# U spread over the heads by transfers from SBUF to SBUF instead of matmuls, new values begun with a transpose, all items in another order

## The chip, the cores and the metric

The kernel runs on one core of a Trainium2 chip. The metric is the device time of the whole program in microseconds. TensorE (PE) multiplies matrices into PSUM, VectorE (DVE) and ScalarE (ACT) work on PSUM and SBUF, GpSimd (POOL) on SBUF alone, and SyncE (SP) issues transfers. Each engine runs its own program in order; they meet through semaphores. PEld is the loading of PE's stationary operand.

## The reference

One transformer block on x of 16 sequences x 512 tokens x 128 channels, all in float32:

```
x = x + attn(layernorm(x))        # 16 heads of 8; a delta rule over chunks, with a running mean of its state
x = x + moe(layernorm(x))         # 8 experts of 176, the best 2 per token, and a shared expert of 352

attn: k, q, v = short_conv(x @ W.T + b)   (4 taps);  beta = sigmoid(...);  k, q normalised per head;  v = silu(v)
  per chunk:  U = inv(I + tril(beta K K^T)) (beta V - beta K W)
              O = Q W_avg * a + Q W * c + (T * Q K^T) U
              W = W + K^T U;   W_avg = c1 W_avg + c2 W + K^T (U w)
  out: O * rsqrt(mean(O^2)) * rms_w, then @ Wout.T + bout
```

## The kernel before

The work comes in 16 steps; one step is 128 tokens of four sequences (four steps to a sequence, four groups of sequences). A step has four sub-blocks j = 0 to 3 of 32 tokens, and each sub-block two halves h = 0, 1 of 16 tokens, in which the triangular system has been solved ahead of the recurrence.

All engines follow one list of 167 items, ORDER, made from the table PLACES: an item with place p stands at p modulo 167 and belongs to the step that began p // 167 periods earlier. So each period of the loop does the projections and the solve of one step, the recurrence of the step before, and the FFN of the one before that (its last parts a period later). An engine walks through the list and does its share of each item; where it has none, it passes on. The items that matter here:

- **prep** (PE): transpose of x, projections k, q, v, beta (three matmuls each), norms, two scales, eight Gram products.
- **conv** (DVE, L850 and L853): four taps over k, q, v. **cross** (POOL) and **solve** (DVE, L888 and L890): the triangular systems.
- **u(j,h)** (PE L461, L466, ACT L682): new values. A matmul of X against minus the identity, then, per sequence, a matmul with the state Wm added to it; ACT copies the rows of the half h into Uh.
- **w(j,h)** (PE L476, DVE L904): the state W in PSUM gets the half's share; DVE spreads it into Wm by heads. The DVE part waits for outputs of j - 1.
- **usum(j)** (POOL L1105, L1107): UF = both halves of Uh, and UZ = UF times a weight. **Z(j)**: the state of the running mean.
- **S(j)** (PE L449, DVE L898): scores into ST. **stage** and **keys** prepare the operands.
- **rep(j)** (PE L491, DVE L918): four matmuls copy UF, for each of the four sequences, to all rows of its 32 tokens in ps_b, and DVE multiplies by a mask into UX, so that each block of 32 rows holds the heads of its own place and zeros elsewhere.
- **O(j)** (PE L501, L504, L508, ACT L688): outputs, from Wm, the running mean and ST times UX.
- **osquare, osum, onorm, oT, xout, ln2, xn2**: norm of O, output projection, residual, second layernorm.
- **ffn**: x2T, logits, fifteen pairs gate(k), up(k) (PE L393 to L395, three matmuls each; ACT L735 silu; DVE L997 product into hid), then twelve parts "down" (PE L563, L564, L568; ACT L729; POOL L1114 to L1118), through three PSUM banks in turn.

PSUM bank ps_b is used by S, rep and O of one j in turn. UX also holds the squares of o at the end of a step. SP has a program of its own: it issues the loads of x two steps ahead and the stores when the sums are done.

Of the kernel before, what the change touches and what calls it, by code (L numbers as in the profile page):

```python
# [55 lines left out]

class Step:
# [31 lines left out]
def per(items, who):  # L89
# [6 lines left out]
        solve=(105, 110, 117, 119, 121, 122, 123, 125, 129, 133, 134, 140, 141, 144, 145, 148, 149, 152, 153, 154,  # L96
        159, 160, 161, 162, 164, 167, 169, 173, 174, 175),
        xout=(335,),
        ffn=(360, 365, 368, 371, 376, 378, 379, 380, 382, 385, 386, 389, 394, 395, 397, 398, 406, 409, 412, 413, 416,
        423, 425, 428, 440, 442, 445, 446, 458, 460, 461, 465, 466, 473, 477, 485, 489, 491, 492, 500, 504, 506, 511,  # L100
        514, 515),
        ln1=(4,),
        xn1=(9,),
        carry=(11,),
        u0=(179, 203, 248, 287),
        ln2=(349,),
        w0=(183, 210, 253, 295),
        prep=(17, 22, 27, 30, 38, 53, 69, 74, 85, 90, 98, 100, 104, 109, 113, 115),
        xn2=(352,),
        S=(186, 216, 250, 303),  # L110
        u1=(187, 221, 260, 302),
        Z=(217, 238, 268, 355),
        keys=(138, 190, 234, 269),
        usum=(191, 202, 251, 297),
        w1=(192, 240, 262, 330),
        rep=(195, 229, 266, 309),
        stage=(137, 196, 207, 285),
        conv=(32, 39, 41, 47),
        O=(200, 244, 281, 313),
        mix=(56,),  # L120
        cross=(57, 59, 65, 66, 68, 70, 76, 80, 87, 88, 96, 97, 103, 107, 116),
        inverse=(58,),
        route=(426,),
        osquare=(314,),
        osum=(317,),
        onorm=(323,),
        oT=(332,),
# [16 lines left out]
def steps(eng, body):  # L144
# [10 lines left out]
    with eng.Fori(SEGS, STEPS - 1, SEGS) as t:  # L155
        for s in range(SEGS):
            body(Step(t, s), s, ORDER)
# [17 lines left out]
def delta_rule_moe_block(nc, x, consts, split, weights, out):  # L175
    with ExitStack() as ctx:
# [6 lines left out]
        def sem(name):  # L183
            return ctx.enter_context(nc.semaphore(name))
# [70 lines left out]
        osq = UX.rearrange("p b d -> p (b d)")  # L255
# [30 lines left out]
        y_out = [sem(f"y_out{u}") for u in range(2)]  # L286
        split_in, w_high_in, weights_split = sem("split_in"), sem("w_high_in"), sem("weights_split")
# [10 lines left out]
        s_sb, w_sb, ux_sb, z_sb, o_summed, o_normed, x1_ready = (  # L298
# [53 lines left out]
        def _(sp):  # L352
            for s in y_out:
                sp.sem_inc(s, 16)
# [862 lines left out]
```

## Time and profile before

| | |
|---|---|
| median of 3 runs | 1476.96 us (1474.71 to 1478.28) |
| the profiled execution | 1472.02 us, span 1470.2 us |
| PE busy | 1311.3 us, 89% of the span |
| PEld busy | 993.9 us, 68% |
| DVE busy | 1149.2 us, 78% |
| ACT busy | 768.1 us, 52% |
| POOL busy | 860.9 us, 59% |
| DMA | 16.28 MB in all, mean 11 GB/s |
| mean granted TensorE clock | 0.981 |

The span is the time from the first to the last instruction; the time of a run has a little more around it. A busy PE is one with a matmul in flight; matmuls overlap, so the start of the next one tells more than the duration. A row of the timeline gives the start, the duration, the engine, the line, what is written from what, and how many instructions of a kind followed each other; in square brackets stand the idle time ahead of it and what ended it. The rows that the prediction uses stand below.

### The profile page before, as it was taken

The numbers are of one execution on the slowest core, as the hardware profiler recorded it, in microseconds if no ns is written. First come the engines' busy times: TensorE is split into PE (matmuls) and PEld (weight loads), VectorE is DVE, ScalarE is ACT, GpSimd is POOL, SyncE is SP. The second block draws the span as 40 slices with busy tenths as digits, with TensorE's granted clock in tenths as the row PEclk, the third lists the DMA queues.
The fourth block names the chain that finished last, engine by engine and source line by source line (L and its number), as shares of the span: only waits on it lengthen the run. The fifth ranks groups of instructions, "written<-read, shape, count | busy, mean of one in ns | idle before, by whom it ended". The sixth has DMA issues, their size and how long they took to land.

```text
span 1470.2 us, 44281 instructions
## 1 busy us (share of the span) xinstructions
PE 1311.3 (89%) x16560; PEld 993.9 (68%) x16560; DVE 1149.2 (78%) x2202; ACT 768.1 (52%) x1829; POOL 860.9 (59%) x1332
## 2 busy tenths in 40 slices
PE   2537699999999999999999999999999999999987
PEld 1123568677776868677686867777686777768776
DVE  4475879798897979798797979888797988977542
ACT  3223355656465555656465565645555565645354
POOL 0417366574756757474676657475674747567233
PEclk9998699999999999999999999999999999999999
DMA  3000000000000000000000000000000000000000
GB/s 155 0 8 2 1 2 2 16 2 17 2 17 2 17 2 2 16 3 19 2 16 2 2 16 2 17 2 19 2 16 2 2 17 2 10 2 9 2 8 8
DMA packets 5409, 16.28 MB, mean 11 GB/s; under 512 B 576, under 2 KB 576, under 8 KB 4800
## 3 DMA queue, kind: packets, MB, share of 16 engines
q1 hardware_dynamic: 5184, 13.28, 2.5%
q8 instruction: 141, 2.31, 0.7%
q14 instruction: 84, 0.69, 0.2%
HBM read 9.09 MB, written 4.19 MB: 9 GB/s over the span
## 4 chain that ended last, share of the span: by engine, by line
PE 39%; DVE 31%; issue 19%; ACT 6%; POOL 3%; DVEq 1%; ACTq 0%; POOLq 0%
DVE X L890 9%; DVE tmp L888 8%; PE ps_prep L432 6%; PE ps_f L393 6%; PE ps_f L395 4%; PE ps_f L394 4%; DVE cv L853 3%; PE ps_b L491 2%; PE ps_f L563 2%; PE ps_prep L427 2%; PE ps_f L564 2%; DVE xn L820 2%; DVE x2n L820 2%; DVE hid L997 2%; PE ps_w L476 1%
## 5 line engine op out<-in xcount | busy, mean ns | idle before, releaser
L997 DVE TENSOR_TENSOR hid<-silu,ps_f 128x512 f32<-128x512 f32 x240 | 164.2, 685 | 123.8 <-PE ps_f L395 96.8
L1105 POOL TENSOR_TENSOR UF<-Uh 128x128 f32<-128x128 f32 x64 | 36.8, 575 | 379.0 <-ACT Uh L682 379.0
L393 PE MATMUL ps_f<-x2T_high,w_low 128*128 128x512 f32 (+1 forms) x496 | 239.4, 483 | 16.6 <-DVE hid L997 13.4
L735 ACT ACTIVATE silu<-ps_f 128x512 f32<-128x512 f32 x240 | 141.3, 594 | 201.0 <-PE ps_f L395 141.8
L729 ACT ACTIVATE wsum<-ps_f,mixw 128x128 f32<-128x128 f32 x576 | 163.1, 369 | 126.7 <-PE ps_f L564 126.6
L890 DVE TENSOR_TENSOR X<-X,tmp 128x960 f32<-128x960 f32 (+14 forms) x240 | 203.1, 846 | 9.3 <-issue 4.7
L888 DVE TENSOR_TENSOR tmp<-G,X 128x960 f32<-128x960 f32 (+14 forms) x240 | 191.3, 797 | 21.3 <-POOL G L1086 13.2
L563 PE MATMUL ps_f<-w_all,hid 128*128 128x128 f32 x1024 | 200.3, 277 | 1.5 <-DVE hid L997 0.9
L564 PE MATMUL ps_f<-w_all,hid 128*128 128x128 f32 x1024 | 198.8, 276 | 0.0
L394 PE MATMUL ps_f<-x2T_low,w_high 128*128 128x512 f32 (+1 forms) x496 | 197.1, 397 | 0.0
L395 PE MATMUL ps_f<-x2T_high,w_high 128*128 128x512 f32 (+1 forms) x496 | 196.7, 397 | 0.0
L1096 POOL TENSOR_TENSOR KX<-K,c_all 128x128 f32<-128x128 f32 x256 | 167.3, 653 | 0.0
L563 PEld LDWEIGHTS ps_f<-w_all,hid 128*128 128x128 f32 x1024 | 156.3, 193 | 4.3 <-ACT wsum L729 1.6
L564 PEld LDWEIGHTS ps_f<-w_all,hid 128*128 128x128 f32 x1024 | 156.3, 193 | 0.0
L432 PE MATMUL ps_prep<-G,c_all 128*128 128x480 f32 x256 | 140.6, 632 | 15.8 <-POOL G L1086 8.8
L1086 POOL TENSOR_TENSOR G<-X,K 128x480 f32<-128x480 f32 (+14 forms) x240 | 152.5, 673 | 1.5
L1097 POOL TENSOR_TENSOR QX<-Q,c_all 128x128 f32<-128x128 f32 x256 | 153.2, 598 | 0.0
L393 PEld LDWEIGHTS ps_f<-x2T_high,w_low 128*128 128x128 f32 (+1 forms) x496 | 91.8, 185 | 72.4 <-DVE hid L997 28.3
L1114 POOL TENSOR_TENSOR wsum<-wsum 128x512 f32<-128x512 f32 x64 | 86.1, 1346 | 90.0 <-ACT wsum L729 90.0
L646 ACT COPY G<-ps_prep 128x480 f32<-128x480 f32 x128 | 71.7, 560 | 118.2 <-PE ps_prep L432 112.9
L394 PEld LDWEIGHTS ps_f<-x2T_low,w_high 128*128 128x128 f32 (+1 forms) x496 | 92.5, 186 | 23.8 <-issue 12.3
L395 PEld LDWEIGHTS ps_f<-x2T_high,w_high 128*128 128x128 f32 (+1 forms) x496 | 92.1, 186 | 23.9 <-issue 0.3
(130 smaller groups left out, 2572.3 us busy)
## 6 DMA issues: line engine op xcount, KB each, us to landing
xin<-in_x SPq DMA_DIRECT2D x16, 256.0 KB, 2.7
out_y<-x SPq DMA_DIRECT2D x16, 256.0 KB, 2.1
hid<-in_split SPq DMA_DIRECT2D x1, 1925.0 KB, 12.6
w_all<-in_weights SPq DMA_DIRECT2D x1, 1352.5 KB, 8.4
c_all<-in_consts SPq DMA_DIRECT2D x1, 1243.0 KB, 5.4
hid<-in_split SPq DMA_DIRECT2D x1, 256.0 KB, 5.6
```

The costliest lines, as they stand in the source:

```text
L393: pe.matmul(o, lhs[1], rhs[0], start=True, stop=False)
L394: pe.matmul(o, lhs[0], rhs[1], start=False, stop=False)
L395: return pe.matmul(o, lhs[0], rhs[0], start=False, stop=True)
L432: mm = pe.matmul(ps_prep[:, 0:GCOLS], blockones, G[:, r * GCOLS:(r + 1) * GCOLS], start=True, stop=True)
L563: pe.matmul(o, hid[:, e, cols], wdown[:, e, :], start=e % 4 == 0, stop=False, skip_group_check=True)
L564: mm = pe.matmul(o, hid[:, E + e // 2, cols], wdown[:, E + e, :], start=False, stop=e % 4 == 3, skip_group_check=True)
L729: ins = act.activation(wsum[:, j % 2, e, :], bank[:, (e % 4) * D:(e % 4 + 1) * D], ACT.Copy, scale=mixw[:, j, e:e + 1])
L888: solve_chain.step(dve.tensor_tensor(tmp[:, :, :, 0:m], over(Ts, 1, 2), over(Xu[:, :, :, s], 3, m), ALU.mult))
L890: ins = dve.tensor_tensor(Xu[:, :, :, s + 1:], Xu[:, :, :, s + 1:], tmp[:, :, :, 0:m], ALU.add)
L997: dve.tensor_tensor(hid[:, k, :], silu[:, k % 2, :], bank[:, :], ALU.mult).then_inc(ffn_dve, 1)
L1096: pool.tensor_tensor(KX[:, s, b], over(Kj[:, b], 1, 4), headmask.rearrange("p (h t) -> p h t", t=CT), ALU.mult)
L1097: pool.tensor_tensor(QX[:, s, b], over(Qj[:, b], 1, 4), groupmask.rearrange("p (h t) -> p h t", t=CT), ALU.mult)
```

## The change

Rep is no longer an item of PE and DVE. UX is zeroed once at the start, and for each j SP issues sixteen transfers, one for each of four heads of a group and each of four sequences, from the rows of UF to the block of UX where the mask was one. Two semaphores, for even and odd j, count the landings; O(j) and the next usum wait for them. New values begin with a transpose of X and not with a matmul against minus the identity, so U, the states and O have the other sign, and minus one is put into the output weights. SP now walks through the same list: load and store are items of it, and the load of a step is issued in the period that uses it. The squares of o go into ST. The list has 169 items, and every place is another.

```diff
+UX_DMA = 16 * GB * 4
+
+def spread_u(n, j):
+    return n.at(NJ // 2 * UX_DMA, (j // 2 + 1) * UX_DMA + 16)
...
-        u0=(179, 203, 248, 287),
+        u0=(192, 211, 249, 296),
-        u1=(187, 221, 260, 302),
+        u1=(199, 226, 262, 310),
-        w0=(183, 210, 253, 295),
+        w0=(195, 220, 256, 304),
-        w1=(192, 240, 262, 330),
+        w1=(206, 235, 283, 346),
-        usum=(191, 202, 251, 297),
+        usum=(202, 207, 254, 308),
-        rep=(195, 229, 266, 309),
+        rep=(205, 245, 272, 328),
-        O=(200, 244, 281, 313),
+        O=(224, 257, 297, 332),
-        Z=(217, 238, 268, 355),
+        Z=(223, 240, 277, 366),
-        prep=(17, 22, 27, 30, 38, 53, 69, 74, 85, 90, 98, 100, 104, 109, 113, 115),
+        prep=(27, 31, 39, 41, 44, 58, 78, 81, 92, 100, 106, 112, 118, 121, 126, 129),
-        conv=(32, 39, 41, 47),
+        conv=(45, 46, 48, 50),
-        ln1=(4,),
+        load=(11,),
+        ln1=(17,),
+        store=(576,),
...
-        osq = UX.rearrange("p b d -> p (b d)")
+        osq = ST.rearrange("p b g t -> p (b g t)")
...
+            def spread(n, j):
+                sp.wait_ge(u_summed, done(n.at(2 * NJ, 2 * j)))
+                plain(sp)
+                sp.wait_ge(o_ps, done(n.at(NJ, j - 1)))
+                plain(sp)
+                heads = lambda t, h: t.rearrange("p (g c) -> p g c", g=4)[:, :, DH * h:DH * (h + 1)]
+                for h in range(4):
+                    for b in range(GB):
+                        sp.dma_start(heads(UX[CT * h:CT * (h + 1), b, :], h),
+                                     heads(UF[CT * b:CT * (b + 1), :], h)).then_inc(ux_in[j % 2], 16)
...
-                mm = pe.matmul(ps_a[:, 0:P], X[:, v, 0, j, :], minus_ident, start=True, stop=fresh,
-                               skip_group_check=True)
+                mm = pe.transpose(ps_a[:, 0:P], X[:, v, 0, j, :], ident)
...
-            def replicate(n, j):
-                pe.wait_ge(u_summed, done(n.at(2 * NJ, 2 * j)))
                 pe.wait_ge(s_sb, done(n.at(NJ, j)))
-                for b in range(GB):
-                    mm = pe.matmul(ps_b[:, b * P:(b + 1) * P], repsel[:, b, :], UF[:, :], start=True, stop=True)
-                mm.then_inc(rep_ps, 1)
-
-            def outputs(n, s, v, j):
-                pe.wait_ge(ux_sb, done(n.at(NJ, j)))
+                pe.wait_ge(ux_in[j % 2], spread_u(n, j))
                 pe.wait_ge(z_sb, done(n.at(NJ, j - 1)))
...
+            dve.memset(UX[:, :, :], 0.0)
...
-                    dve.tensor_scalar(wout_s[:, :], wout, rmsw, None, ALU.mult).then_inc(ready, 1)
+                    dve.tensor_scalar(wout_s[:, :], wout, rmsw, -1.0, ALU.mult, ALU.mult).then_inc(ready, 1)
...
-            def replicate(n, j):
-                dve.wait_ge(rep_ps, done(n.at(NJ, j)))
-                dve.wait_ge(o_ps, done(n.at(NJ, j - 1)))
-                dve.tensor_tensor(UX[:, :, :], ps_b[:, :].rearrange("p (b d) -> p b d", b=GB), over(diagmask, 1, GB),
-                                  ALU.mult).then_inc(ux_sb, 1)
...
-                pool.wait_ge(rep_ps, done(n.at(NJ, j - 1)))
+                pool.wait_ge(ux_in[(j - 1) % 2], spread_u(n, j - 1))
                 pool.wait_ge(z_ps, done(n.at(NJ, j - 1)))
```

In the new order PE has these items between u(0,1) and O(0): projection k, keys 1, w(0,1), projection q, x2T, projection v, u(1,0), logitsT, beta, logits, gate 0, w(1,0), up 0, gate 1, Z(0). Between u(3,1) and O(3) it has gate 14, up 14, keys 0, S(3) and down 0 to 4. In the old order up 1 came after gate 1, Z(3) stood behind u(0,1), and behind u(3,1) stood S(3), keys 0, down 0, rep(3), down 1, O(3) and down 2 to 5. On DVE the new order has conv 0, conv 1, logits, conv 2, conv 3, w(1,0), up 0; the old one had conv 0, logits, conv 1, conv 2, up 0, w(1,0), up 1, conv 3.

## Rows read from the trace of the kernel before

**Rows 1.** Windows view, steady stretch: window and length, then busy us (instructions) per engine.
```profile
341.74:1265.00 923.26, 880.76 (x11345) 673.99 (x11346) 785.32 (x1505) 520.86 (x1252) 596.05 (x911) 1.00 0.03 9
```

**Rows 2.** Timeline of SP, two stores of x1: start us, us, instruction, count.
```profile
341.74 0.35 SPq L370 DMA_DIRECT2D out_y<-x  x1
...
1266.40 82.81 SPq L370 DMA_DIRECT2D out_y<-x  x2
```

**Rows 3.** Waits in that stretch: who for whom, us in total, times, longest.
```profile
DVE hid L997 <- PE ps_f L395: 61.0, 44, 1.9
...
PEld ps_f L393 <- DVE hid L997: 20.1, 44, 1.1
```

**Rows 4.** Groups by line and shape, whole run: count, busy us, mean ns, idle before.
```profile
L491 PE MATMUL ps_b<-UF,c_all 128*128 128x128 f32 x512 | 72.0, 285 | 3.9 <-POOL UF L1105 1.9 <-DVE ST L898 1.0
...
L461 PE MATMUL ps_a<-c_all,X 128*128 128x128 f32 x256 | 55.4, 299 | 42.7 <-DVE X L890 31.5 <-DVE Wm L904 11.2
...
L918 DVE TENSOR_TENSOR UX<-ps_b,c_all 128x512 f32<-128x512 f32 x64 | 43.7, 683 | 6.7 <-PE ps_b L491 6.7
...
L439 PE MATMUL ps_a<-c_all,K 128*128 128x128 f32 x64 | 18.8, 293 | 0.2 <-ACT Uh L682 0.2
```

**Rows 5.** Timeline of PE around u(3,1), rep(3) and O(3) of one step.
```profile
560.46 0.50 PE L393 MATMUL ps_f<-x2T_high,w_low 128*128 128x512 f32 x1 [0.31 <-DVE hid L997]
...
562.53 0.49 PE L461 MATMUL ps_a<-c_all,X 128*128 128x128 f32 x2 [0.40 <-DVE Wm L904]
...
566.42 1.13 PE L491 MATMUL ps_b<-UF,c_all 128*128 128x128 f32 x8
567.38 0.39 PE L563 MATMUL ps_f<-w_all,hid 128*128 128x128 f32 x2
...
569.26 0.43 PE L501 MATMUL ps_b<-Wm,Q 128*32 128x128 f32 x8
...
570.13 0.94 PE L568 MATMUL ps_f<-w_all,hid 128*128 128x128 f32 x6
...
574.48 0.83 PE L568 MATMUL ps_f<-w_all,hid 128*128 128x128 f32 x6
```

**Rows 6.** Timeline of PE in the same step: u(0,1), Z(3), k, v, up1.
```profile
506.43 0.39 PE L461 MATMUL ps_a<-c_all,X 128*128 128x128 f32 x2
...
506.99 0.48 PE L476 MATMUL ps_z<-UZ,KTb 128*32 128x32 f32 x32
507.40 0.50 PE L393 MATMUL ps_prep<-xT_high,w_low 128*128 128x512 f32 x1
...
511.48 0.50 PE L393 MATMUL ps_prep<-xT_high,w_low 128*128 128x512 f32 x1
...
518.59 0.40 PE L393 MATMUL ps_f<-x2T_high,w_low 128*128 128x512 f32 x1
```

**Rows 7.** Timeline of POOL in that step, the sums of j = 0 and 3.
```profile
509.11 0.45 POOL L1105 TENSOR_TENSOR UF<-Uh 128x128 f32<-128x128 f32 x1
...
564.03 0.96 POOL L1105 TENSOR_TENSOR UF<-Uh 128x128 f32<-128x128 f32 x1 [7.15 <-ACT Uh L682]
```

**Rows 8.** Timeline of SP at the start, first and fifth of five transfers.
```profile
0.88 0.39 SPq L355 DMA_DIRECT2D xin<-in_x  x1
...
2.74 0.67 SPq L359 DMA_DIRECT2D hid<-in_split  x1
```

**Rows 9.** DMA view: the transfers' queue, and a store (issue to landing, us).
```profile
q1 hardware_dynamic: 5184, 13.28, 2.5%
...
out_y<-x SPq DMA_DIRECT2D x16, 256.0 KB, 2.1
```

**Rows 10.** Timeline of DVE in that step, the convolution.
```profile
513.21 1.44 DVE L850 TENSOR_SCALAR cv<-pre,w_all 128x512 f32<-128x512 f32 x3 [0.88 <-ACT pre L635]
...
515.19 4.06 DVE L853 SCALAR_TENSOR_TENSOR cv<-pre,w_all,cv 128x512 f32<-128x512 f32 x6
...
520.96 2.08 DVE L853 SCALAR_TENSOR_TENSOR cv<-pre,w_all,cv 128x512 f32<-128x512 f32 x3
```

More of the change, by code:

```diff
@@ L95 @@
 PLACES = dict(
[L96 to L101, printed above, removed]
-        ln1=(4,),
-        xn1=(9,),
@@ L119 @@
-        O=(200, 244, 281, 313),
[L120 to L127, printed above, removed]
+        solve=(117, 123, 124, 131, 132, 134, 136, 137, 142, 145, 148, 149, 151, 153, 156, 158, 161, 162, 165, 166,
+        169, 170, 172, 173, 174, 179, 181, 184, 187, 188),
+        onorm=(340,),
+        ffn=(378, 381, 385, 387, 390, 391, 394, 398, 400, 403, 410, 413, 417, 420, 421, 422, 427, 429, 432, 436, 439,
@@ new lines @@
+        carry=(29,),
+        u1=(199, 226, 262, 310),
+        xn2=(370,),
+        usum=(202, 207, 254, 308),
+        keys=(146, 203, 242, 279),
+        stage=(147, 204, 228, 302),
+        rep=(205, 245, 272, 328),
+        conv=(45, 46, 48, 50),
+        O=(224, 257, 297, 332),
+        inverse=(61,),
+        mix=(63,),
+        cross=(64, 68, 70, 74, 77, 86, 90, 95, 96, 97, 99, 104, 109, 111, 130),
+        store=(576,),
+        route=(445,),
+        osquare=(333,),
+        osum=(337,),
@@ L154, in steps @@
         body(Step(0, c), c, at(c))
-    with eng.Fori(SEGS, STEPS - 1, SEGS) as t:
+    with eng.Fori(SEGS, STEPS - SEGS + 1, SEGS) as t:
         for s in range(SEGS):
@@ L286, in delta_rule_moe_block @@
         y_out = [sem(f"y_out{u}") for u in range(2)]
+        ux_in = [sem(f"ux_in{k}") for k in range(2)]
         split_in, w_high_in, weights_split = sem("split_in"), sem("w_high_in"), sem("weights_split")
@@ L352, in _ @@
         def _(sp):
-            for s in y_out:
+            for s in y_out + ux_in:
                 sp.sem_inc(s, 16)
@@ L369, in store, with body @@
                 sp.wait_ge(y_ready, done(n.at(NJ, NJ - 1)))
+                plain(sp)
                 sp.dma_start(out[n.at(1)], x1[:, u]).then_inc(y_out[u], 16)
-            load(Step(0, 1), 1)
-            load(Step(0, 2), 0)
-            with sp.Fori(2, STEPS - 3, 2) as t:
-                for u in range(2):
-                    load(Step(t, u + 1), 1 - u)
-                    store(Step(t, u).back(2), u)
-            load(Step(0, STEPS - 1), 1)
-            for n in range(STEPS - 4, STEPS):
-                store(Step(0, n), n % 2)
+            def spread(n, j):
+                sp.wait_ge(u_summed, done(n.at(2 * NJ, 2 * j)))
+                plain(sp)
+                sp.wait_ge(o_ps, done(n.at(NJ, j - 1)))
+                plain(sp)
+                heads = lambda t, h: t.rearrange("p (g c) -> p g c", g=4)[:, :, DH * h:DH * (h + 1)]
[3 more added lines that the diff above has]
+                                     heads(UF[CT * b:CT * (b + 1), :], h)).then_inc(ux_in[j % 2], 16)
+            def body(n, s, items):
+                for lag, item in items:
+                    kind, j = item[0], item[1]
+                    m, sm = n.back(lag), (s - lag) % SEGS
+                    u = sm % 2
+                    if kind == "load":
+                        load(m, u)
+                    elif kind == "store":
+                        store(m, u)
+                    elif kind == "rep":
+                        spread(m, j)
+            steps(sp, body)
             for s in y_out:
```

28 lines of the change are left out of this document (14 added, 14 removed).

## The prediction

> **What bounds the kernel now.** I read the page's busy line first (the table above): TensorE (PE) leads, VectorE (DVE) follows, then GpSimd (POOL). Then I asked for the middle stretch alone, eleven whole steps: PE 880.8 of 923.3 us busy (95%), DVE 785.3 (85%), POOL 65%, granted clock 1.00, its upper level, 2.4 GHz [rows 1]. The stores of x1 give the period: the issues at 341.74 and 1266.40 are eleven steps apart, 924.66 / 11 = 84.1 us a step [rows 2]. Last I read who waits in that stretch. DVE waits 61.0 us for the matmuls of gate and up, 5.5 us a step; the weight loads of PE wait 20.1 us for DVE's products into hid, 1.8 us a step [rows 3]. So PE sets the pace nearly everywhere, and DVE, busy 785.3 / 11 = 71.4 us a step, is close behind and holds PE back in places. A change that takes work from PE should be worth nearly that work, as long as DVE doesn't become the later of the two. SyncE (SP) has almost nothing to do: a store and a load each step.
>
> **What goes.** The four "rep" items of a step. Each is eight PE instructions (L491, 512 in all over 64 items) and one DVE multiply of 0.683 us (L918) [rows 4]. On PE an item counts from its first start to the start of what follows: rep(3) starts at 566.42, the next item at 567.38, so 0.96 us [rows 5]. Four make 3.84 us a step; by the busy column, 72.0 / 16 = 4.5, but that overlaps the next item, so I take 3.84. DVE loses 4 x 0.683 = 2.73 us a step.
> The eight "u" items of a step begin with one instruction where they had two: the matmul against minus the identity is two instructions (L461, 256 over 128 items), a transpose of the same size is one (L439, 64 over 64 items) [rows 4]. One instruction of this size is 0.96 / 8 = 0.12 us, so 0.96 us a step. No row has a transpose that later matmuls add to; bounds are 0 and twice that, and I keep 0.96, since both operations stand in the rows with equal mean durations (293 and 299 ns). PE loses 4.8 us a step.
>
> **What comes instead.** Sixteen transfers of 4 KB from UF to UX for each of the 64 (step, j), issued by SP after UF is summed, and outputs O(j) waits for their landing. No row shows a transfer from SBUF to SBUF, nor one with runs of 32 bytes. What a transfer costs SP: the first and fifth issue at the start are 1.86 us apart over four spacings, 0.465 us each, of which the first was busy 0.39 [rows 8]; in the loop a store takes SP 0.35 us [rows 2], with a like gap of 0.07 us 0.42. The fifth took 0.67 us [rows 8], say 0.72 with its gap. From issue to landing a store of 256 KB takes 2.1 us [rows 9]. So sixteen take 15 x 0.465 + 2.1 = 9.1 us (8.4 at 0.42; 12.9 at 0.72). SP is then busy 64 x 0.465 = 30 us of a step, which it has.
> Ahead of them lies the sum. From the start of u(j,1) on PE to the end of UF on POOL it is 3.13 us for j = 0 (506.43 to 509.56) and 2.46 for j = 3 (562.53 to 564.99) [rows 5 to 7]; I take 2.5. So O(j) can start 11.6 us after u(j,1) (10.9 to 15.4).
> What PE has to do in between, in the new order:
> O(0): in the old order u(0,1) starts at 506.43 and up1 at 518.59, 12.16 us [rows 6]. The new order has the same items between u(0,1) and O(0), with Z(0) for Z(3), a like item, and without rep(0) (0.96) and O(0) itself (0.87, as O(3) from 569.26 to 570.13 [rows 5]). Two transposes take off 0.24. That leaves 10.1 us, so O(0) would wait 1.5 us.
> O(3): from u(3,1) at 562.53 to down5 at 574.48 are 11.95 us, less rep(3) and O(3), plus gate14 and up14, which now come after u(3,1) (560.46 to 562.53, 2.07), less 0.12: 12.1 us [rows 5]. No wait.
> O(1) has nine gates and ups, norms, two scales, a score, keys and four items of the recurrence ahead of it, more than O(3) has; I count O(3)'s 12.1. O(2) has eleven gates and ups and six Grams, more still. No wait.
> Behind O(0) in PE's queue stand up1 and u(1,1), and behind "w(1,0)" in DVE's queue stands up0's product. That DVE item waits for O(0) by its code, and u(1,1) waits for it.
>
> **The new place of the convolution.** In the old order DVE mixes the four convolution items with products for PE; in the new they stand nearly in one block ahead of w(1,0). They are 1.44 + 4.06 + 2.08 us, with 0.6 for three small logits operations [rows 10]: 8.2 us. The block begins 1.73 us after the projection of v starts on PE (511.48 to 513.21 [rows 6, 10]). In the new order that projection starts 511.48 - 506.43 - 0.41 - 0.96 - 0.12 = 3.6 us after u(0,1) (Z(3), 506.99 to 507.40 [rows 6], and rep(0) gone). So the block ends at 3.6 + 1.7 + 8.2 = 13.5 and w(1,0) at 14.1. PE, without a wait for the transfers, is ready for u(1,1) at 10.1 + 0.87 + 0.8 = 11.8 and would stand 2.3 us. Here DVE is later than the transfers, so the 1.5 us wait of O(0) is hidden by DVE up to a landing near 12.6. Of the 1.8 us a step that PE waits for hid in the old order [rows 3], I count a third, 0.6, to this place. The new loss is 1.7 us if nothing else moves, 0 if DVE, with 2.7 us less to do and not waiting for PE as long, comes to this block earlier. I take more than the middle, 1.2 us, for other places of the new order that I haven't walked through.
>
> **Sum.** 4.8 - 1.2 = 3.6 us a step, in the fourteen steps where FFN and recurrence run side by side: 50 us. The first step of the recurrence runs beside little PE work, its outputs wait for transfers but DVE's solve holds the end: nothing. In the last one the four projections ahead of O(0) are gone, some 3 us, and O(0) waits 4.5 us, which eats its gain: nothing. The load of x now stands in SP's queue behind the transfers of rep(3) and six places ahead of its use; SP comes free some twenty places earlier, so it is on time; if not, its landing, some 2 us like a store's, would be late each step. The store waits for y long finished. Zeroing UX once and the squares of o in ST instead of UX: nothing, the first under the weights' landing (0.7 us at most, like L918).
> The profiled execution has a span of 1470.2 and a time of 1472.0 us; by the sum it would take 1422. The median of the runs shown is 4.9 above it, 1477, and so I forecast 1427 us.
>
> **Rivals.**
> 1. PE gets all of it: nothing new waits, 4.8 x 14 = 67 and a few more at the ends: 1407. For it: PE at 95% and DVE with 12 us idle a step. Against: the block of the convolution. Chance 0.18.
> 2. DVE takes over the pace: the step shrinks by what DVE loses, 2.73 us, and not by what PE loses: 38 us, 1439; with the whole 2.3 us standing at u(1,1) it is 1442. For it: 85% busy, PE's 1.8 us a step of waits for hid. Chance 0.18.
> 3. The small transfers are dearer than an issue row, and the outputs wait. At 0.72 us each (the fifth row) O(j) can start after 15.4 us: O(0) is 2.8 late beyond DVE's cover, O(1) and O(3) 3.3 each, together 9.4 against 3.6 gained: 5.8 x 14 = 81 us slower, 1558. It decides from 0.59 us a transfer on: there 15 x 0.59 + 4.6 = 13.5, and the three waits (0.9, 1.4, 1.4) make 3.6. For it: the 128 runs of 32 bytes in each transfer. A packet in the trace has 113 ns on average (2.5% of 16 x 1470 us over 5184 packets [rows 9]); if eight on an engine cost so much each, a transfer takes 0.9 us. Against: those packets carry 2.6 KB each, eighty times more. Chance 0.12.
> The Trainium skill, DMA: Bandwidth & Descriptors, Specifications, says that below 512 B a DMA engine reads, modifies and writes and stays below its line rate; its section "Why small descriptors are slow (HBM only)" says that transfers from SBUF to SBUF don't pay. No run here shows either; by the first this rival comes true, by the second the forecast stands.
> 4. Each transfer waits for the landing of the one before it: 16 x 2.1 = 34 us a j, over 130 a step, more than the step has, so above 2000 us. Against: at the start SP issues five within 1.9 us, without a landing between them [rows 8]. Chance 0.02.
> [...]
>
> **How the numbers follow.** Forecast 0.50 (its own range 1412 to 1437), rivals 0.18, 0.18, 0.12, 0.02. Range 1395 to 1475: below it lies the case that other waits of the old order go too, above it rivals 3 and 4. This kernel's runs differ by about 0.2%, so no change is within 3 us. Faster: the forecast and rivals 1 and 2, less a rest for waits that I haven't seen, 0.83; same 0.04; slower 0.13.
>
> **What would show it.** SP's issues 0.42 to 0.47 us apart; PE's wait ahead of O(j) small or none, with a DMA as releaser if rival 3 holds; a PE wait for Wm ahead of u(1,1) of 1 to 2 us; the store's period at 80 to 81 us; L491 and L918 gone, L461 at one instruction. I am wrong if the period is above 83, or if the steps are shorter and the ends give it back.

## The result, and the profile after

The changed kernel takes 1548.28 us (median of 4 runs, 1543.44 to 1552.36) against 1476.93 us (1474.71 to 1478.28) for the kernel before, measured on the same chip: a ratio of 1.0483, with a 95% interval of 1.0447 to 1.0519. It is slower by 71 us, where 50 us less were forecast. The profiled execution took 1550.42 us with a span of 1548.6.

First the stretches of one step. I cut a step where TensorE begins the transpose of xn, the projection of v, the norms, the scale of the keys and the first gram product, where the last gram product ends, and where the next transpose begins. The columns are start:end, length, then busy time (and instructions) of PE, PEld, DVE, ACT and POOL, then the granted clock, the DMA share and GB/s. One step of the kernel before:

```profile
core 0: us, PE busy (x) PEld busy (x) DVE busy (x) ACT busy (x) POOL busy (x), PEclk, DMA share, GB/s
505.05:511.48 6.43, 5.91 (x114) 5.08 (x105) 6.13 (x16) 4.48 (x12) 5.59 (x11) 1.00 0.18 49
511.48:524.38 12.90, 12.44 (x170) 8.93 (x168) 11.94 (x23) 8.29 (x15) 2.49 (x6) 1.00 0.06 21
524.38:531.00 6.62, 6.55 (x51) 4.54 (x51) 4.47 (x6) 6.56 (x12) 3.45 (x9) 1.00 0.00 1
531.00:540.32 9.32, 9.32 (x151) 6.26 (x150) 5.33 (x8) 3.49 (x10) 5.42 (x8) 1.00 0.01 2
540.32:556.89 16.57, 16.49 (x203) 10.35 (x202) 12.93 (x31) 7.97 (x17) 16.48 (x25) 1.00 0.01 2
556.89:588.44 31.55, 29.40 (x371) 26.16 (x369) 30.62 (x57) 16.81 (x51) 20.97 (x27) 1.00 0.01 2
```

The same step of the changed kernel:

```profile
523.43:529.78 6.35, 4.66 (x99) 2.94 (x89) 5.89 (x16) 3.49 (x10) 4.97 (x12) 1.00 0.03 3
529.78:542.30 12.52, 9.38 (x156) 6.07 (x159) 10.07 (x19) 8.43 (x15) 1.80 (x5) 0.94 0.15 28
542.30:549.55 7.25, 7.25 (x111) 5.53 (x101) 5.65 (x9) 6.52 (x12) 4.62 (x11) 0.86 0.09 10
549.55:559.26 9.71, 8.09 (x112) 5.49 (x111) 4.15 (x7) 2.95 (x8) 5.27 (x6) 1.00 0.08 6
559.26:578.09 18.83, 18.75 (x196) 12.18 (x198) 13.53 (x33) 9.40 (x20) 11.93 (x24) 1.00 0.06 4
578.09:610.58 32.49, 29.24 (x356) 26.75 (x356) 29.26 (x55) 17.08 (x51) 23.42 (x28) 0.95 0.07 12
```

In the kernel before PE is never idle for long, but in five of the six stretches another engine is about as full: DVE in the first two (6.13 of 6.43 and 11.94 of 12.90), ACT in the third (6.56 of 6.62), POOL in the fifth (16.48 of 16.57), DVE in the last (30.62 of 31.55). Only in the fourth is PE full alone, and none of the four copies stands there. In the changed kernel PE is idle for 3.1 us of the second stretch, 1.6 of the fourth and 3.3 of the last, the stretches of O(0), O(1) and O(3); besides, it is idle for 1.7 us of the first, and the gram products take 2.3 us longer.

Why PE stands there is seen in its timeline around O(0) (start, length, engine, line, what; in brackets the idle time before it and what ended it):

```profile
536.01 0.46 PE L506 MATMUL ps_z<-UZ,KTb 128*32 128x32 f32 x32
539.58 0.43 PE L525 MATMUL ps_b<-Wm,Q 128*32 128x128 f32 x8 [3.11 <-DMA UX<-UF]
539.82 0.40 PE L528 MATMUL ps_b<-Zm,QZ 128*32 128x128 f32 x8
```

and in the waits of the whole run (engine, line and what it waited for; us in total, times, longest), as [rows 3] of before:

```profile
PEld ps_b L525 <- issue: 88.0, 37, 11.9
PE ps_b L525 <- issue: 83.4, 37, 11.8
DVE Wm L927 <- PE ps_b L532: 78.0, 31, 6.3
DVE osum L944 <- ACT ST L714: 39.4, 16, 12.2
PEld ps_b L525 <- DMA UX<-UF: 34.4, 9, 4.6
PE ps_b L525 <- DMA UX<-UF: 33.4, 9, 4.5
```

L525 is the first matmul of O. "Issue" stands where the profile shows nothing that was waited for; but in the ten steps of the table below O(0), O(1) and O(3) each start 0.04 to 0.09 us after the last landing, so the landing is what they wait for under either name. Together PE waits there 83.4 + 33.4 = 116.8 us, and DVE behind it 78.0 (the copy of W waits for O) and 39.4 (the sum of the squares of o). In the kernel before PE waits 0.8 us at its first matmul of O (L501) and DVE 3.1 us for the squares, and the copy of W never waits for O.

SP's queue shows what the landing waits for (first the issues, then bytes and the median time to landing), to set beside [rows 8] and [rows 9]:

```profile
708.76 11.18 SPq L397 DMA_DIRECT2D UX<-UF  x16
720.30 0.37 SPq L386 DMA_DIRECT2D out_y<-x  x1
```
```profile
UX<-UF SPq DMA_DIRECT2D x1024, 4.0 KB, 1.8
out_y<-x SPq DMA_DIRECT2D x16, 256.0 KB, 2.1
q1 hardware_dynamic: 152640, 17.54, 7.3%
```

Sixteen issues fill SP's queue for 11.18 us; the median one is busy 0.601 us and the next begins 0.644 after the start of it. From issue to landing it takes 1.8 us, and the DMA engines are busy 7.3%. By these medians the last block lands 15 x 0.644 + 1.8 = 11.5 us after the first issue; the means of the ten steps are 12.0 to 12.6, since six in a hundred issues take over 0.8 us. What makes it late is the issuing: the first issue of a group, with an empty queue, takes as long as the others (0.604 us), and at the median each transfer, from the first to the sixteenth, lands 1.2 us after the end of its own issue, so nothing piles up behind SP. The Trainium skill, DMA: Bandwidth & Descriptors, "Issuing engines are not separate DMA queues", says that the time to initiate a DMA is usually small relative to the DMA itself; here one issue is busy for a third of the time to its landing, and the sixteen for six times that time.

### The profile page after: what moved, and what is told of

It is laid out like the page before. It is cut to its first block, busy times and chain, and to the rows that moved or that the text cites. A ratio compares the mean times of both kernels' runs of the same rounds, so it can differ in the third digit from the quotient of the medians.

```text
span 1548.6 us, 44095 instructions
## 1 busy us (share of the span) xinstructions
PE 1266.6 (82%) x15920; PEld 951.4 (61%) x15920; DVE 1103.5 (71%) x2139; ACT 773.9 (50%) x1829; POOL 827.0 (53%) x1332
## 4 chain that ended last, share of the span: by engine, by line
PE 52%; issue 16%; DVE 16%; SPq 8%; POOL 4%; ACT 2%; DMA 1%; DVEq 1%; POOLq 0%; ACTq 0%
SPq L397 8%; PE ps_f L424 7%; PE ps_f L587 6%; PE ps_f L425 6%; PE ps_f L588 6%; PE ps_f L426 6%; PE ps_prep L463 4%; DVE tmp L911 4%; DVE X L913 3%; POOL G L1101 2%; PE ps_b L480 2%; PE ps_f L592 2%; PE ps_a L496 2%; PE ps_prep L458 2%; DVE stat L831 2%
## 5 line engine op out<-in xcount | busy, mean ns | idle before, releaser
L424 PE MATMUL ps_f<-x2T_high,w_low 128*128 128x512 f32 (+1 forms) x496 | 249.1, 502 | 4.2 <-issue 2.4
L911 DVE TENSOR_TENSOR tmp<-G,X 128x960 f32<-128x960 f32 (+14 forms) x240 | 211.7, 882 | 31.2 <-POOL G L1101 13.2
L587 PE MATMUL ps_f<-w_all,hid 128*128 128x128 f32 x1024 | 205.5, 283 | 15.2 <-DVE hid L1014 11.2
L425 PE MATMUL ps_f<-x2T_low,w_high 128*128 128x512 f32 (+1 forms) x496 | 203.2, 410 | 0.0
L588 PE MATMUL ps_f<-w_all,hid 128*128 128x128 f32 x1024 | 202.6, 280 | 0.0
L426 PE MATMUL ps_f<-x2T_high,w_high 128*128 128x512 f32 (+1 forms) x496 | 201.7, 407 | 0.0
L587 PEld LDWEIGHTS ps_f<-w_all,hid 128*128 128x128 f32 x1024 | 161.2, 199 | 18.9 <-DVE hid L1014 14.2
L588 PEld LDWEIGHTS ps_f<-w_all,hid 128*128 128x128 f32 x1024 | 160.6, 198 | 0.0
L1111 POOL TENSOR_TENSOR KX<-K,c_all 128x128 f32<-128x128 f32 x256 | 155.0, 605 | 0.0
L463 PE MATMUL ps_prep<-G,c_all 128*128 128x480 f32 x256 | 137.1, 619 | 14.4 <-POOL G L1101 7.0
L927 DVE TENSOR_TENSOR Wm<-ps_w,c_all 128x512 f32<-128x512 f32 x128 | 87.4, 683 | 85.6 <-PE ps_b L532 78.0
L1112 POOL TENSOR_TENSOR QX<-Q,c_all 128x128 f32<-128x128 f32 x256 | 136.7, 534 | 0.0
L525 PE MATMUL ps_b<-Wm,Q 128*32 128x128 f32 x480 | 28.0, 307 | 116.8 <-issue 83.4
```

The source lines that it names most:

```text
L424: pe.matmul(o, lhs[1], rhs[0], start=True, stop=False)
L425: pe.matmul(o, lhs[0], rhs[1], start=False, stop=False)
L426: return pe.matmul(o, lhs[0], rhs[0], start=False, stop=True)
L463: mm = pe.matmul(ps_prep[:, 0:GCOLS], blockones, G[:, r * GCOLS:(r + 1) * GCOLS], start=True, stop=True)
L587: pe.matmul(o, hid[:, e, cols], wdown[:, e, :], start=e % 4 == 0, stop=False, skip_group_check=True)
L588: mm = pe.matmul(o, hid[:, E + e // 2, cols], wdown[:, E + e, :], start=False, stop=e % 4 == 3, skip_group_check=True)
```

## The experiments

For each run I give the ratio to the kernel before on the same chip with its 95% interval, and the mean length of the stretches over ten steps, the fifth to the fourteenth, worked out from the starts of PE's items in its trace (us). xT is the transpose of xn, v the projection of v, kscale the scale of the keys, gram0 and gram7 the first and last gram product. The runs come from several chips, on which the kernel before took 1475.3 to 1476.9 us:

| run | time | ratio | xT to v | to norms | to kscale | to gram0 | to end of gram7 | to next xT | step |
|---|---|---|---|---|---|---|---|---|---|
| before | 1476.9 | 1 | 6.72 | 13.00 | 6.62 | 9.33 | 16.58 | 31.89 | 84.14 |
| after | 1548.3 | 1.0483 | 6.34 | 13.39 | 7.27 | 9.40 | 18.83 | 33.63 | 88.87 |
| e1_eight | 1467.6 | 0.9948 | 6.43 | 10.87 | 7.34 | 8.82 | 18.93 | 31.32 | 83.71 |
| e2_order | 1509.4 | 1.0210 | 6.78 | 11.53 | 7.22 | 9.46 | 19.71 | 32.05 | 86.75 |
| e3_transpose | 1474.3 | 0.9994 | 6.80 | 12.98 | 6.62 | 9.34 | 16.50 | 31.84 | 84.08 |
| e4_onerun | 1526.3 | 1.0346 | 6.43 | 12.67 | 7.03 | 9.25 | 18.86 | 32.70 | 86.93 |
| e5_hop | 1467.3 | 0.9958 | 6.40 | 10.95 | 7.37 | 8.80 | 18.93 | 31.24 | 83.69 |
| e6_old | 1526.2 | 1.0346 | 6.62 | 12.89 | 6.60 | 9.35 | 16.48 | 35.15 | 87.09 |
| e7_filler | 1540.7 | 1.0438 | 6.56 | 12.66 | 6.45 | 10.47 | 19.00 | 33.00 | 88.14 |
| e8_relax | 1467.1 | 0.9942 | 6.49 | 10.86 | 7.31 | 8.81 | 19.06 | 31.33 | 83.85 |
| e9_late | 1497.1 | 1.0148 | 6.72 | 12.98 | 6.62 | 9.33 | 16.59 | 33.14 | 85.38 |
| e10_early | 1493.6 | 1.0118 | 6.73 | 12.98 | 7.91 | 9.27 | 16.58 | 31.81 | 85.27 |
| e11_solve | 1482.9 | 1.0049 | 6.20 | 10.87 | 7.39 | 8.81 | 21.90 | 29.10 | 84.26 |
| e12_norm | 1563.4 | 1.0576 | 10.27 | 10.93 | 7.42 | 8.80 | 22.45 | 31.10 | 90.99 |
| e13_old | 1485.4 | 1.0070 | 6.90 | 12.91 | 6.61 | 9.32 | 16.49 | 32.44 | 84.66 |
| e14_quarter | 1473.9 | 0.9991 | 6.73 | 12.99 | 6.62 | 9.34 | 16.58 | 31.78 | 84.04 |
| e15_conv | 1524.6 | 1.0316 | 6.72 | 11.17 | 12.28 | 9.26 | 16.59 | 32.20 | 88.23 |

**e1_eight: half of the transfers; half of UX stays zero, so O is not the reference's.**
```
-UX_DMA = 16 * GB * 4
+UX_DMA = 16 * 2 * 4
-                    for b in range(GB):
+                    for b in range(2):
                         sp.dma_start(heads(UX[CT * h:CT * (h + 1), b, :], h), ...
```


> The changed kernel with eight of the sixteen transfers of each j: the blocks of sequences 2 and 3 of UX are left out and stay zero. Theory A (issue): the outputs wait for SP, which needs 0.644 us a transfer; with eight, O(j) can start 7 x 0.644 + 1.8 + 2.5 = 8.8 us after u(j,1), before PE gets there, so the waits of 7.6 us a step and the half clock behind them go: a step of 78 to 79 us in place of 88.6, 1410 us (1395 to 1430). Theory B (order): the new order costs the time, and the waits move to other items: above 1500 us.


Ratio 0.9948 [0.9931, 0.9964]. PE's waits ahead of O go, and with them 81 us. This run halves the bytes together with the issues; e5_hop parts the two. But the gain that I had forecast beneath them is not there either; the step is 0.4 us shorter than before, not 3.6.

**e2_order: the changed order, with U copied by matmuls and the mask as before.**
```
-        rep=(205, 245, 272, 328),
+        rep=(219, 253, 289, 326),
-                    elif kind == "rep":
-                        spread(m, j)          # and replicate() of the kernel before on PE and DVE
```


> The new order and the transposes with the old rep: U copied by matmuls and masked on VectorE, each rep put a few places ahead of its O; no transfers. Theory A: the order is innocent, the time is that of the kernel before less the transposes, 1463 us (1450 to 1480). Theory B: the order is at fault, above 1520 us.


Ratio 1.0210 [1.0173, 1.0247]: 34 us slower than before on that chip (1475.5), against 12 us faster expected. Between this run and e1_eight lie the copies of U on PE and DVE: 42 us. The granted clock is at 0.5 for 51 us between 330 and 1250 us of this run, where it is 3 in the kernel before and 20 in e1_eight; what part of the 34 and the 42 us that makes, no run separates.

**e3_transpose: the kernel before, with the transposes alone.**
```
-                mm = pe.matmul(ps_a[:, 0:P], X[:, v, 0, j, :], minus_ident, start=True, stop=fresh,
-                               skip_group_check=True)
+                mm = pe.transpose(ps_a[:, 0:P], X[:, v, 0, j, :], ident)
```


> The kernel before with the transposes alone. If PE sets the pace, eight times 0.11 us a step go: 1463 us (1457 to 1470). If a transpose that later matmuls add to costs as much as the pair of instructions, or VectorE sets the pace: 1477 us.


Ratio 0.9994 [0.9981, 1.0007]: no difference. A u item of PE is 0.11 us shorter in the trace, as worked out (0.12), and the step is as long as it was.

**e4_onerun: UF and UX laid out so that each row of a transfer is one run of 128 bytes.**
```
-                heads = lambda t, h: t.rearrange("p (g c) -> p g c", g=4)[:, :, DH * h:DH * (h + 1)]
+                heads = lambda t, h: t[:, 4 * DH * h:4 * DH * (h + 1)]
```


> The changed kernel with UF and UX laid out so that the eight columns of the four heads of one transfer lie side by side: each row is one run of 128 bytes and not four of 32. PE reads UX, UZ and U through strided views. If SP's issue time grows with the runs, it falls from 0.60 to about 0.35 us as for the loads of x, O(j) can start 15 x 0.40 + 1.8 + 2.5 = 10.3 us after u(j,1), and a step takes about 79 us: 1410 us (1395 to 1435). If SP pays for each transfer from SBUF to SBUF as such, the issue stays at 0.60 and the time at 1548 us. If PE pays for strided operands, the steps are longer than SP's issue explains.


Ratio 1.0346 [1.0324, 1.0369]. An issue is busy 0.591 us instead of 0.601, the next starts after 0.633 instead of 0.644. A quarter of the runs leaves the issue as it was, so it is not the runs of 32 bytes. The run is 22 us faster than the changed kernel. 1.8 of the 1.9 us that a step is shorter lie in the second, fourth and last stretch; PE's three waits there add up to 6.4 us a step instead of 7.3, and where the rest comes from I did not follow.

**e5_hop: five transfers, by way of device memory, with the layout of e4_onerun.**
```
+                sp.dma_start(uf_dram[j % 2], UF[:, :]).then_inc(uf_out[j % 2], 16)
+                sp.wait_ge(uf_out[j % 2], n.at(NJ // 2 * 16, (j // 2 + 1) * 16 + 16))
                 for h in range(4):
-                    for b in range(GB):
-                        sp.dma_start(heads(UX[CT * h:CT * (h + 1), b, :], h), ...
+                    cols = slice(4 * DH * h, 4 * DH * (h + 1))
+                    sp.dma_start(UX[CT * h:CT * (h + 1), :, cols],
+                                 uf_dram[j % 2].rearrange("(b p) c -> p b c", b=GB)[:, :, cols])
```


> The changed kernel, but the sixteen transfers of a chunk group are replaced by five: U goes to a scratch of 64 KB in device memory in one transfer, SP waits for its landing, and four transfers (one per head residue, each over all four sequences, 128 B runs) bring it back into the zeroed blocks. Nothing is left out. Theory A (what the change lost on its transfers is the time that SP needs to issue sixteen of them, 0.64 us each, so that the last lands some 12 us after U): the way now takes about 0.6 + 2 + 4 x 0.64 + 2 = 7 us, which is what eight transfers took, so TensorE's waits before O go and the time is that of the run with eight transfers, 1468 us; range 1460 to 1485. Theory B (it is the landing and the traffic into SBUF, not SP, that is late): two landings behind each other are no better than sixteen issues, over 1510 us.


Ratio 0.9958 [0.9940, 0.9976], 1467.27 us, within a tenth of a per cent of the number expected, and nothing is left out of it. It is 5% faster than the changed kernel, and 0.4% faster than the kernel before. Its issues:

```profile
509.87 0.34 SPq L401 DMA_DIRECT2D uf_dram<-UF  x1
511.50 1.74 SPq L406 DMA_DIRECT2D UX<-uf_dram  x4
```

and their landings:

```profile
uf_dram<-UF SPq DMA_DIRECT2D x64, 64.0 KB, 1.5
UX<-uf_dram SPq DMA_DIRECT2D x256, 16.0 KB, 1.7
```

Five issues and two landings are over within some 5 us of the first issue (511.50 + 1.74 + 1.7 of landing - 509.87), where sixteen take 12, and PE no longer waits ahead of any O. More bytes are moved than by the sixteen (64 KB out and 64 KB back, against 64 KB), and two landings stand one behind the other, so theory A stands: the number of issues on SP was the price. Under "Rules for kernel authors" the same page of the Trainium skill says that many small transfers should be made one and that under 64 KB most is overhead; these runs agree: 16 transfers of 4 KB 1548 us, one of 64 KB and four of 16 KB 1467.

**e6_old: the five transfers in the old order, with O(0) and O(3) moved later.**
```
-        O=(200, 244, 281, 313),
+        O=(213, 248, 285, 324),      # O(0) ahead of w(1,0); O(3) behind down 3, with osquare, osum, onorm, oT behind it
```


> The same five transfers, but all items in the order of the kernel before, with two moves that give the transfers room: O(0) stands just ahead of w(1,0), and O(3) with what follows it (squares, sum, norm) behind the fourth down projection. SP's transfers stand behind the sum of the U halves. Theory A (the changed order alone costs about 34 us, as the run with the changed order and the copies on TensorE showed, and taking the copies off TensorE gives back about 42): about 1475 - 42 = 1433 us, range 1425 to 1450. Theory B (the 42 us were to be had only because the changed order had spoiled the step, and in the old order TensorE's copies lay beside VectorE's work): 1465 us or more.


Ratio 1.0346 [1.0328, 1.0365]: neither theory. The first five stretches are as long as before (51.9 us against 52.3) although three of the four copies are gone from them, and the last is 3.3 us longer, most of it by my own move: the norm of o came too late for its transpose, as this row of the waits shows (16.4 us in the kernel before; the difference is 2.1 us a step):

```profile
PEld ps_b L552 <- DVE o L960: 50.7, 16, 5.1
```

**e7_filler: useless matmuls ahead of the waits.**
```
+                for _ in range((14, 5, 0, 10)[j]):
+                    pe.matmul(ps_b[:, 3 * P:4 * P], ident, ident, start=True, stop=True, skip_group_check=True)
                 pe.wait_ge(ux_in[j % 2], spread_u(n, j))
```


> The changed kernel, with matmuls of no use (128x128, into columns of the O bank that nobody reads) ahead of the wait for the transfers: 14 before O(0), 5 before O(1), 10 before O(3), 0.22 us each, so that TensorE works while it would stand. Nothing is left out. Theory A (a good part of the loss is that the granted clock falls to 0.5 behind each of these waits, 85 us of such windows in the run against 3 before): the clock stays at 1.00, the waits are as long as before, and 30 to 50 us come back: about 1508 us, range 1490 to 1520. Theory B (only the waits cost; VectorE sets the pace where the clock is low): 1540 us or more, since the wait itself is unchanged.


Ratio 1.0438 [1.0415, 1.0461], 8 us less than the changed kernel, and the two intervals overlap. The clock of the changed kernel, and then that of this run:

```profile
core 0: 1548.6 us, clock 0.940
```
```profile
core 0: 1540.5 us, clock 0.969
```

In the changed kernel the granted clock goes down to 0.5, that is 1.2 GHz, behind the waits ahead of O(0) and O(3), for 85 us in all between 330 and 1250 us; with the fillers it is 20 us of that stretch, and PE's idle time ahead of O falls from 116.8 to 34.7 us. 65 us less at the lower level gave back 8. The reason stands in the times from u(j,1) to O(j), which the landing sets: for j = 0, 1, 3 they are 14.8, 15.0 and 14.8 us here and 14.4, 15.1 and 14.5 in the changed kernel. PE is done with its work ahead of O(1) a microsecond sooner after u(1,1), and that microsecond goes into fillers and waiting. So theory A falls for this kernel; what the lower level costs where no landing sets the time is not shown by this run.

**e8_relax: e5_hop, and W waits for O only where it must.**
```
-                dve.wait_ge(o_ps, done(n.at(NJ, j - 1)))
+                if h == 1:
+                    dve.wait_ge(o_ps, done(n.at(NJ, j - 1)))
```


> The changed kernel with the five transfers, and one wait made weaker: VectorE's copy of the state W waits for the O of the chunk group before only for the second half of a group, the one that overwrites the buffer which that O reads. Theory A (part of what the changed order costs, about 34 us in all, is that VectorE, in whose queue the solve, the convolution and the norms stand, waits there for O): 15 us or more below the run with five transfers alone. Theory B (VectorE would wait for the state's matmuls or for the next value anyway): within 5 us of that run.


Ratio 0.9942 [0.9922, 0.9963], 1467.13 us: the same as e5_hop. That wait costs nothing once the transfers are quick.

**e9_late and e10_early: more matmuls, in two places.** The kernel before, with the copies of one sub-block j (a chunk group, in the words of the expectations) done three times.
```
-                for b in range(GB):
+                for b in (3 if j == 3 else 1) * list(range(GB)):       # e10_early: j == 1
                     mm = pe.matmul(ps_b[:, b * P:(b + 1) * P], repsel[:, b, :], UF[:, :], start=True, stop=True)
```


> The kernel before, with the four matmuls that copy U over the heads done three times over for chunk group 3 only (the same values are written again): 2 x 0.89 = 1.8 us more work for TensorE in every step, at a place that lies beside VectorE's solve. Theory L (a step is a loop of two stages: one from the transpose of xn to the last gram product, which TensorE, POOL and ScalarE carry, and one of the solve, which VectorE carries at 96 per cent while TensorE is busy 92 per cent of 31.9 us and so has 2.4 us free): within 8 us of before, 1468 to 1484. Theory T (TensorE's total work sets the step, as the prediction had it): 1.8 x 15 = 27 us more, about 1503.

> The kernel before, with the same two more rounds of four matmuls for chunk group 1 instead, which stand between the norms and the scale of the keys, where TensorE is busy 99 per cent of 6.6 us. Theory L (the loop of two stages): all of the 1.8 us come on the step, 15 x 1.8 = 27 us, about 1503, range 1495 to 1510. Theory T (TensorE's total work): the same 27 us; so the two theories part by the other run, and this one shows that an added matmul does cost where the loop goes through TensorE.


Ratios 1.0148 [1.0127, 1.0168] and 1.0118 [1.0094, 1.0141]: 21 and 18 us. Of the 1.78 us added to a step 1.24 and 1.13 come through, beside the solve as well as ahead of it. Theory L, that PE has 2.4 us free beside the solve, falls; I take the reason to be that O(3) and the norm of o stand behind that place, but did not try it.

**e11_solve and e12_norm: the solve earlier, and then the norm of the next step.** Both on top of e8_relax; in the list of items, the first three solve parts stand behind the routing, S(2) and w(2,1), and each later one where the one three before it stood; e12_norm has also ln1 and xn1 right behind the last solve part and the transpose of xn behind u(0,0).
```
-        solve=(117, 123, 124, 131, 132, 134, 136, ...
+        solve=(105, 112, 114, 117, 123, 124, 131, ...
```


> The changed kernel with five transfers and the weaker wait of W, and the solve begun earlier in VectorE's list: its first part behind the routing, each later part where the one three places ahead of it stood. Nothing else moves, and nothing is left out. Theory L (the loop goes through the solve; VectorE is busy 71 per cent of the 19 us of the gram products and starts the solve 6 us after POOL's last gram product): the step gets 1 to 2.5 us shorter, so 15 to 37 us, about 1442, range 1430 to 1455. Theory T (TensorE's total work and its list set the step): 1462 us or more.

> The run before it, and besides the first norm of the next step on VectorE right behind the last part of the solve, ahead of the residual that waits for TensorE, with the transpose of xn ahead of S(0) and w(0,0) in TensorE's list. Theory L: what the earlier solve wins is passed on to the next turn of the loop at once, another 0.5 to 1.5 us of a step, about 1425, range 1412 to 1445. Theory T: 1462 us or more.


Ratios 1.0049 [1.0033, 1.0064] and 1.0576 [1.0535, 1.0616]. Against e8_relax, the last stretch of e11_solve is 2.2 us shorter and the gram products take 2.8 us longer, since DVE solves where PE waits for its products into hid (20.9 us of PE in eleven steps, 2.1 in e8_relax). In e12_norm PE waits 2.7 us a step for Wm ahead of u(0,1), where it was 1.1 in e11_solve, and 2.5 us for ACT ahead of the output projection, and the first stretch is 3.8 us longer. Neither move gained anything.

**e13_old: the five transfers in the old order, with O(0) alone moved.**
```
-        O=(200, 244, 281, 313),
+        O=(213, 248, 285, 317),      # O(0) ahead of w(1,0); the other places only count the new items
```


> The old order with five transfers and transposes again, but this time O(3), its squares, sum and norm stand where they stood; only O(0) is moved, ahead of w(1,0). Nothing is left out. Theory B (in the old order each stretch is held by more than one engine, so that TensorE's copies can go without the step getting shorter): the first 52.25 us of the step become 51.9 as before, the solve's 31.9 lose the 0.9 of rep(3) and gain some 2 of waiting for the transfers: 84 us a step, 1465 to 1485. Theory T (TensorE's matmuls set the step, so 3.84 + 0.96 us come off in any order): about 1435, below 1450.


Ratio 1.0070 [1.0048, 1.0092]: 10 us slower than before, with 4.8 us of PE's work off each step. PE comes to O(3) early here and waits 2.4 us a step for the landing, so the last stretch says nothing of the copies. But the second to fifth, in which PE waits for no landing and two of the copies are gone, are 0.2 us shorter together. Theory B.

**e14_quarter: a quarter of the copies, so that O is not the reference's.**
```
-                for b in range(GB):
+                for b in range(1):
                     mm = pe.matmul(ps_b[:, b * P:(b + 1) * P], repsel[:, b, :], UF[:, :], start=True, stop=True)
```


> The kernel before, with one of the four matmuls of each copy of U over the heads; the other three quarters of the copied bank keep what stood there, so O is not the reference's. It takes 4 x 3 x 0.22 = 2.7 us of matmuls off every step and changes nothing else, no order and no transfer. Theory T: 0.75 of it comes back, as 0.70 of the added 1.8 us came on the step where they were added: 2.0 x 15 = 30 us, about 1446, range 1436 to 1455. Theory B: what is taken away is not what ends last there; within 8 us of before, 1468 or more.


Ratio 0.9991 [0.9976, 1.0005]. One step of it, to be laid over that of before:

```profile
506.79:513.23 6.44, 5.36 (x110) 4.42 (x100) 6.14 (x16) 4.48 (x12) 5.60 (x11) 1.00 0.15 52
513.23:526.13 12.90, 12.44 (x168) 8.92 (x168) 11.85 (x23) 8.29 (x15) 2.48 (x6) 1.00 0.06 20
526.13:532.75 6.62, 5.88 (x45) 3.88 (x45) 4.47 (x6) 6.56 (x12) 3.44 (x9) 1.00 0.00 1
532.75:542.08 9.33, 9.33 (x150) 6.27 (x150) 5.33 (x8) 3.50 (x10) 5.43 (x8) 1.00 0.01 2
542.08:558.65 16.57, 15.99 (x197) 9.69 (x196) 12.93 (x31) 7.97 (x17) 16.48 (x25) 1.00 0.01 2
558.65:590.22 31.57, 28.76 (x365) 25.49 (x364) 30.64 (x57) 16.73 (x51) 21.19 (x27) 1.00 0.01 2
```

PE's busy time falls from 5.91 to 5.36, 6.55 to 5.88, 16.49 to 15.99 and 29.40 to 28.76, and each stretch is as long as before to 0.02 us. What was taken off PE became idle time of PE, and its waits in the stretch of [rows 1] say for whom:

```profile
PE ps_b L520 <- DVE o L935: 14.6, 11, 1.3
PE ps_f L393 <- ACT silu L735: 8.1, 11, 0.7
PE ps_prep L393 <- ACT pre L635: 6.3, 11, 0.6
PE ps_prep L432 <- ACT G L646: 5.5, 11, 0.5
```

The first is 7.5 us in the kernel before, and the other three do not appear there. They come once a step; together they grew by 27 us in eleven steps, 2.5 a step, about as much as was taken off. Theory B.

**e15_conv: the taps as a block and the norms earlier, in the kernel before.**
```
-        conv=(32, 39, 41, 47),
+        conv=(32, 39, 41, 42),       # the last tap behind the third
-        prep=(17, 22, 27, 30, 38, 53, ...
+        prep=(17, 22, 27, 30, 38, 47, ...   # the norms behind up1, not up3
```


> The kernel before, with two items moved as the changed order has them: the last convolution tap stands right behind the third, ahead of up0, w(1,0) and up1 on VectorE, and the norms stand behind up1 on TensorE instead of up3, so that four gate and up projections come after the norms. Theory C (this part of the new order is what costs 34 us: TensorE waits while VectorE does the taps, and the projections come back in the stretch of the gram products): 1490 us or more. Theory D (it only shifts work from one stretch to the next; the cost lies elsewhere in the order): within 8 us of before, 1468 to 1484.


Ratio 1.0316 [1.0279, 1.0354]: 49 us. The two stretches concerned, first up to the norms and then up to the scale of the keys:

```profile
525.88:536.95 11.07, 7.98 (x116) 5.44 (x115) 9.99 (x19) 7.06 (x13) 2.48 (x6) 1.00 0.07 21
536.95:548.71 11.76, 11.76 (x102) 9.39 (x103) 6.50 (x10) 8.25 (x14) 3.80 (x10) 0.85 0.01 2
```

PE is idle for 3.1 us of the first while DVE does the taps, and then has the four projections to do ahead of the scale of the keys, at a mean granted clock of 0.85; how much of the 49 us is the clock isn't separated. The changed order pays a part of the first as well (PE is idle for 1.3 us there in one step of e2_order) and defers the projections into the gram products: 1.5 us won up to the norms, 3.1 lost there (e2_order against before). So that part of the order can cost as much as theory C says; that it is the whole of the 34 us isn't shown, since this run puts the projections into another stretch than the changed order does.

## Why the prediction was wrong

**The transfers (the step that turned the sign).** I put an issue at 0.465 us, by the spacing of large loads at the start [rows 8]; it is 0.644. So O(j) can start 14.0 us after u(j,1) by the medians, not 11.6; over the ten steps O(0), O(1) and O(3) start 14.4, 15.1 and 14.5 us after it. What PE has to do in between was worked out well for two of the three: PE has come to O(0) after 10.8 us (10.1 forecast), to O(3) after 12.1 (12.1), to O(1) after 13.8 (I had counted 12.1). The three waits are 3.6, 1.3 and 2.4 us a step, 7.3 together, where I had one of 1.5, hidden by DVE. Their price in whole runs is after less e5_hop: 81 us (77 by the ratios).
Rival 3 had just this, at 0.72 us an issue 1558 us, deciding from 0.59 on; I gave it 0.12, because I argued about the size of packets. Its reason is wrong (e4_onerun; the packets added since before, 147456, took 7.3% of 16 x 1548.6 less 2.5% of 16 x 1470.2 us, some 8 ns each), its mechanism right. That its time comes within 10 us of the result is in part luck: it sets 9.4 us of waits against 3.6 us of gain, where 7.3 and 0.4 were measured (e1_eight). The fifth issue of [rows 8], 0.67, was the nearer row, and there was no row of a small transfer to choose against it. Rival 4 is refuted: the issues don't wait for landings.

**"PE sets the pace nearly everywhere" (the step under it).** From PE busy 95% [rows 1] I concluded that work taken from PE is worth nearly that work. e14_quarter takes 2.7 us a step off PE and gains nothing; e9_late and e10_early add 1.8 and lose 1.1 to 1.2. Both hold at once, because in the stretches where the copies stand PE shares the end with another engine, as the windows of one step and the waits of e14_quarter show and the mean over eleven steps hides. The Trainium skill, Perfetto Trace Analysis, "Identifying the Most-Contended Engine", says that matmul busy time is not a good measure of how close a kernel is to roofline, because pipelined instructions look smaller in the trace; that reason no run here tests, but the busy share did mislead here. Under "Optimization Strategy" the same page says that the most contended engine may change over time; the windows of the step before agree: ACT in the third stretch, POOL in the fifth, DVE in the last.

**The copies, -54 us.** They gave 42, and only in the changed order (e2_order to e1_eight, 3.0 us of step for 3.84 of PE); in the old order none (e14_quarter, and e13_old outside its last stretch).

**The transposes, -13 us.** The instruction was costed right, its worth is nothing (e3_transpose).

**The new order, +17 us.** It is +34 (e2_order), or 2.7 us a step for 1.2. I looked for the loss at u(1,1), behind the taps. The wait for Wm that I forecast there came, at nearly the size taken: 1.3 us a step in e1_eight and e5_hop, 0.9 in e2_order, none before, and none in the changed kernel, where PE waits at O(0) instead. But PE waits as much again ahead of u(0,0) and u(0,1) (1.4 and 1.2 us in e5_hop, 0.6 and 0.3 before), which I had not walked through. The stretch with u(1,1) became shorter by 1.5 us all the same, because projections went out of it; the loss is in the gram products, where the projections come that PE didn't do beside the taps. Which items of the order make up the 34 us, and how much of it is the clock, is not settled beyond that.

The sum by these terms: transposes -1, order +35, copies -42, waits +81, together 73 for the 71 us measured. The terms follow one another from run to run, so they must add up, apart from the chips; each holds only in the order in which it was taken. Without the waits the whole exchange is worth 8 us (e5_hop), not 50.

## What to carry to other kernels

Before a busy share is turned into a gain, cut one period into its stretches and look in each for a second engine that is as full: what is taken from the first can then become idle time and nothing else, as here in the old order. Count transfers by the time that their queue needs to issue them, and take the dearest issue in the trace as the price of a kind that it doesn't show; few large transfers by way of device memory were here quicker than many small ones inside SBUF. A rival whose deciding point (0.59 us) lies between two rows of the trace (0.42 and 0.72) deserves far more than one chance in eight.

## What the runs showed of the hardware

A transfer of 4 KB from 32 partitions to 32 partitions inside SBUF holds SP's queue 0.60 us (the changed kernel), 0.59 where its rows are one run of 128 bytes and not four of 32 (e4_onerun); a transfer of 16 KB from device memory into 32 partitions holds it 0.43 (1.74 us for four, with the gaps), one of 64 KB from SBUF to device memory 0.34 (both e5_hop), a store of 256 KB 0.37 (the changed kernel). I had expected the place of the source to make no difference to the issue; which of source, partitions or address pattern makes it, the runs don't tell.

Behind PE's waits ahead of O(0) and O(3) its granted clock was 0.5 (1.2 GHz) for 85 us between 330 and 1250 us of the changed kernel, and yet little of that could be won back there, where the landings set the time: with PE kept at work and 65 us of it gone, the run was 8 us shorter (e7_filler).
